# A third buffer of x, a fourth buffer of projection slabs, and an earlier load of the last residual

**Profiler page.** The page is one execution under the profiler, slowest core; times in us unless marked ns, Lnnn a source line. Parts: engine busy times, 40 slices in busy tenths (PEclk is TensorE's granted clock), DMA queues, the critical chain, the costliest instruction groups (busy, mean ns, idle before and its releaser), DMA issues.

```text
span 2655.3 us, 46730 instructions; the slowest of 8 cores (2574.8 to 2655.3 us)
## 1 busy us (share of the span) xinstructions
PE 2155.7 (81%) x15808; PEld 1396.5 (53%) x15808; DVE 1163.8 (44%) x2602; ACT 918.2 (35%) x1674; POOL 567.2 (21%) x584
## 2 busy tenths in 40 slices
PE   4998899888889899599997677667576585879986
PEld 2554444756666676376664454444344354555542
DVE  3554454124234334433773333333233342438788
ACT  4332223435454455353322333333232232422210
POOL 0010000000000000000004333333232333337664
PEclk9999999989999999899998898888888897989998
DMA  7799875677676753999997999999999988999996
GB/s 165 142 147 146 144 127 89 167 171 169 180 163 159 195 159 106 178 151 133 130 160 234 330 331 328 326 315 332 280 309 260 286 260 264 304 290 301 316 334 247
DMA packets 188506, 586.11 MB, mean 221 GB/s; under 512 B 35814, under 2 KB 56870, under 8 KB 175478
## 3 DMA queue, kind: packets, MB, share of 16 engines
q0 software_dynamic: 96672, 239.47, 45.3%
q1 hardware_dynamic: 89302, 335.26, 39.2%
q10 hardware_dynamic: 2304, 8.39, 0.9%
HBM read 582.73 MB, written 235.93 MB: 308 GB/s over the span
## 4 chain that ended last, share of the span: by engine, by line
PE 49%; DMA 28%; issue 7%; DVE 6%; another core or an unknown queue 5%; ACT 2%; POOL 2%; SPq 0%; DVEq 0%; ACTq 0%; POOLq 0%
DMA wr<-wbf 7%; PE pb L468 6%; DMA xg<-x1s,xtok 6%; PE pb L801 5%; PE pb L822 4%; PE pb L632 4%; PE pb L514 4%; PE pb L851 4%; PE pb L524 4%; PE pb L455 4%; DMA ysl<-ysb 4%; DMA wst<-wstd 4%; PE pb L866 3%; DMA yt<-ysl,sl_u 3%
## 5 line engine op out<-in xcount | busy, mean ns | idle before, releaser
L851 PE MATMUL pb<-xT,wr 128*128 128x256 bf16 x2032 | 293.2, 303 | 175.0 <-DMA wr<-wbf 109.7
L1327 DVE COPY ysb<-pb 128x512 f32<-128x512 f32 x381 | 246.0, 686 | 429.3 <-PE pb L866 203.1
L851 PEld LDWEIGHTS pb<-xT,wr 128*128 128x128 bf16 x2032 | 211.0, 107 | 228.2 <-issue 187.8
L1943 POOL DMA_INDIRECT xg<-x1s,xtok x254 | 253.9, 999 | 74.7 <-issue 69.0
L866 PE MATMUL pb<-wr,hT 128*128 128x512 bf16 x1016 | 259.7, 399 | 4.2 <-issue 3.2
L801 PE MATMUL pb<-x1ln_fm,sw_sb 128*128 128x256 bf16 x2048 | 240.9, 276 | 16.7 <-issue 9.2
L1891 POOL DMA_DIRECT2D wbf<-wx x64 | 36.1, 566 | 891.6 <-PE pb L579 459.1
L524 PE MATMUL pb<-xTb,wst 128*128 128x256 bf16 x1536 | 190.3, 281 | 42.2 <-DMA wst<-wstd 38.6
L801 PEld LDWEIGHTS pb<-x1ln_fm,sw_sb 128*128 128x128 bf16 x2048 | 191.2, 99 | 60.9 <-issue 25.4
L839 PE MATMUL pb<-iI128b,xg 128*128 128x128 bf16 x2032 | 139.2, 223 | 102.5 <-DMA xg<-x1s,xtok 86.4
L839 PEld LDWEIGHTS pb<-iI128b,xg 128*128 128x128 bf16 x2032 | 127.8, 100 | 134.8 <-issue 108.5
(11 more groups left out here) (209 smaller groups left out, 2999.2 us busy)
## 6 DMA issues: line engine op xcount, KB each, us to landing
ysl<-ysb SPq DMA_DIRECT2D x254, 512.0 KB
wbf<-wx POOLq DMA_DIRECT2D x64, 1024.0 KB, 26.5
wr<-wbf SPq DMA_DIRECT2D x64, 1024.0 KB, 5.7
wst<-wstd SPq DMA_DIRECT2D x96, 512.0 KB, 5.5
xin<-x_pre SPq DMA_DIRECT2D x24, 1024.0 KB, 12.5
sw_sb<-sw POOLq DMA_DIRECT2D x16, 1024.0 KB, 32.6
xin<-x_own SPq DMA_DIRECT2D x8, 1024.0 KB, 12.7
xres<-x_own SPq DMA_DIRECT2D x16, 512.0 KB, 6.7
```

What stands on the lines that cost most here:

```text
L851: mm = t.matmul(pb[2 + b % 2][:, hc * BT:(hc + 1) * BT], wr[b % NWR][:, kc * EH + hc * 128:kc * EH + hc * 128 + 128], xT[b % 2][:, kc, :], ...
L1327: v.tensor_copy(ysb[b % NYS][:, q // 2, (q % 2) * 512:(q % 2) * 512 + 512], pb[4 + q][:, :]).then_inc(b_ye, 1)
L1943: g.indirect_dma_start(out=xg[b % NXG][:, j, :], out_offset=None, in_=x1s[:, :], in_offset=bass.IndirectOffsetOnAxis(ap=xtok[:, col:col + ...
```

**Starting point.**

| | us |
|---|---|
| median of 3 runs | 2730.22 |
| the three runs | 2657.51, 2730.22, 2818.51 |
| the profiled execution's own time | 2656.88 |
| its span (slowest core) | 2655.3 |
| spans of the 8 cores | 2574.8 to 2655.3 |

**Task.**

```python
x = x + _layernorm(_L0_attn_ref(_layernorm(x), Wq, Wk, Wv, Wo, Wg, bg, Wog))
x = x + _layernorm(_L0_ffn_ref(_layernorm(x), router_w, router_b, w1, b1, w2, b2, sw1, sb1, sw2, sb2))

# attention: 8 heads, DK 128, DV 256
alpha = sigmoid((x @ Wg + bg) / 16)
def step(state, inp):
    qt, kt, vt, at = inp
    state = at[..., None, None] * state + kt[..., None] * vt[:, :, None, :]
    return state, einsum('bhk,bhkv->bhv', qt, state)
return out * sigmoid(x @ Wog) @ Wo

# mixture: 64 experts of width 256, top 8 of each token; 2 shared ones of width 2048
probs = softmax(xf @ router_w + router_b); tw, ti = top_k(probs, 8); tw = tw / sum(tw)
routed = sum over e of cw_e * (silu(xf @ w1[e] + b1[e]) @ w2[e] + b2[e])
shared = sum over s of silu(xf @ sw1[s] + sb1[s]) @ sw2[s] + sb2[s]
return routed + shared
```

**Patch.** x has three buffers in the prefix (the third lies over a tile, Gbf, that the prefix writes only at its end), and a pair's load waits for the pair three before it. Slabs have four buffers in the own part; the fourth lies where an x buffer was, so its first load waits until that one is read. The last chunk's residual goes to a tile of its own, over a value tile that is free by then, and is issued a chunk sooner. b2 and sb2 move behind other tiles that are loaded early, and are loaded after the shared weights.

```diff
--- before.py
+++ after.py
@@ -32,7 +32,7 @@
 NXL = 6
 NYS = 3
 NFC, NGC = 16, 4
-NWS, NMC = 3, 7
+NWS, NMC = 4, 7
 NOH = 8
 NOTOK = float(1 << 20)
 WP = 2080
@@ -146,11 +146,12 @@
     a_ = Strip(A0, A1)
     Wv_sb = a_.take("Wv_sb", [128, 8, H * DV], BF16)
     Wk_sb = a_.take("Wk_sb", [128, 8, H * DK], BF16)
-    wst = [a_.take(f"wst{i}", [128, 8, 256], BF16) for i in range(NWS)]
+    wst = [a_.take(f"wst{i}", [128, 8, 256], BF16) for i in range(NWS - 1)]
     xTb = [a_.take(f"xTb{i}", [128, 8, 256], BF16) for i in range(3)]
     xin = [None, a_.take("xin1", [128, 2, D], F32)]
     xln = [a_.take(f"xln{i}", [128, D], BF16) for i in range(2)]
     A6 = A1 - 4096
+    wst += [nc.alloc_sbuf_tensor_at("wst3", [128, 8, 256], BF16, offset=a_.at)]
     xin[0] = a_.take("xin0", [128, 2, D], F32)
     x1n = [nc.alloc_sbuf_tensor_at(f"x1n{i}", [128, D], BF16, offset=A6 + 2048 * i) for i in range(2)]
 
@@ -159,6 +160,8 @@
     v_tm = [own.take(f"v_tm{i}", [128, H * DV], BF16) for i in range(2)]
     y_sb = [own.take(f"y_sb{i}", [128, D], F32) for i in range(2)]
     xres = own.take("xres", [128, D], F32)
+    xresL = nc.alloc_sbuf_tensor_at("xresL", [128, D], F32,
+                                    offset=A1 + span([128, 16, D], BF16) + span([128, H * DV], BF16))
     ogT = [own.take("ogT0", [128, 16, 256], BF16)]
     qT = own.take("qT", [128, H, 256], BF16)
     kT = own.take("kT", [128, H, 256], BF16)
@@ -176,6 +179,7 @@
     xln += [pre.take(f"xln{i}", [128, D], BF16) for i in range(2, 16)]
     kd = [pre.take(f"kd{i}", [128, H * DK], BF16) for i in range(10)]
     G_sb = pre.take("G_sb", [128, 8, H * DK], F32)
+    xin.append(nc.alloc_sbuf_tensor_at("xin2", [128, 2, D], F32, offset=pre.at))
     Gbf = pre.take("Gbf", [128, 8, H * DK], BF16)
 
     mix = Strip(own.at, SB_END)
@@ -234,12 +238,13 @@
     rb_sb = ffa.take("rb_sb", [1, NE], BF16)
     b1_sb = ffa.take("b1_sb", [64, EH], F32)
     sb1T_sb = ffa.take("sb1T_sb", [128, 16, 2], F32)
-    b2_sb = ffa.take("b2_sb", [64, D], BF16)
-    sb2_sb = ffa.take("sb2_sb", [2, D], BF16)
     ohf = ffa.take("ohf", [64, 128], F32)
     st6 = [ffa.take(f"st6_{i}", [128, 2, 6], F32) for i in range(3)]
     mv = [ffa.take(f"mv_{i}", [128, 2], F32) for i in range(3)]
     rstd = [ffa.take(f"rstd_{i}", [128, 1], F32) for i in range(3)]
+    assert ffa.at <= A1 - 8192
+    b2_sb = ffa.take("b2_sb", [64, D], BF16)
+    sb2_sb = ffa.take("sb2_sb", [2, D], BF16)
 
     x1ln_fm = nc.alloc_sbuf_tensor_at("x1ln_fm", [128, 8, N_OWN], BF16, offset=A1)
     A3 = A1 + span([128, 8, N_OWN], BF16)
@@ -312,8 +317,8 @@
     xo = [ffo.take(f"xo{i}", [128, D], F32) for i in range(3)]
 
     d_ce, d_c0, d_wg, d_wk, d_wv, d_wo, d_sl = (sem(n) for n in ("d_ce", "d_c0", "d_wg", "d_wk", "d_wv", "d_wo", "d_sl"))
-    d_x = [sem(f"d_x{i}") for i in range(2)]
-    d_ws = [sem(f"d_ws{i}") for i in range(NWS)]
+    d_x = [sem(f"d_x{i}") for i in range(3)]
+    d_ws = [sem(f"d_ws{i}") for i in range(NWS - 1)]
     d_xr = sem("d_xr")
     d_st = [sem(f"d_st{i}") for i in range(2)]
     l_st, l_mv, l_ln, l_rs, l_nm, l_x, l_tr, l_fm = (
@@ -339,7 +344,9 @@
     d_xo = [sem(f"d_xo{i}") for i in range(3)]
     d_xg = [sem(f"d_xg{i}") for i in range(NXG)]
     d_yt = [sem(f"d_yt{i}") for i in range(NYT)]
-    d_s0 = [sem(f"d_s0{i}") for i in range(3)]
+    d_s0 = [sem(f"d_s0{i}") for i in range(2)] + [sem("d_ws3_s02")]
+    d_ws += [d_s0[2]]
+    SLABS3 = 12 * (NT // 2) // NWS
     d_y = [sem(f"d_y{i}") for i in range(3)]
     r_zero, r_v, r_tr, r_fm, r_lg, r_lc, r_m, r_rk, r_rkc = (
         sem("r_" + n) for n in ("zero", "v", "tr", "fm", "lg", "lc", "m", "rk", "rkc"))
@@ -365,7 +372,7 @@
         return n % 16 if n < 2 * NPP else n % 2
 
     def xbuf(p):
-        return xin[p % 2] if p < NPP + 3 else xin[1]
+        return xin[p % 3] if p < NPP + 3 else xin[1]
 
     def k_at(b):
 
@@ -823,6 +830,7 @@
                           sw2_sb[:, kc, half * 512:(half + 1) * 512], start=(kc == 0), stop=(ex == 0 and kc == 15))
         if ex == 1:
             t.wait_ge(c_ct, 2)
+            t.wait_ge(d_gc, 16 * NGC)
             t.matmul(pb[6 + half][:, :], cwT[:, ti * 128:(ti + 1) * 128], b2_sb[:, half * 512:(half + 1) * 512],
                      start=False, stop=False)
             mm = t.matmul(pb[6 + half][:, :], iones2b[:, :], sb2_sb[:, half * 512:(half + 1) * 512],
@@ -876,7 +884,7 @@
         t.wait_ge(a_S, 2 * 4 * (NT - 1))
         t.wait_ge(a_og, 4 * NT)
         t.wait_ge(d_fc, 16 * NFC)
-        t.wait_ge(d_gc, 16 * NGC)
+        t.wait_ge(d_gc, 16 * (NGC - 2))
         t.wait_ge(r_zero, 1)
         for n in range(4):
             pe_spot(t, n)
@@ -937,7 +945,7 @@
 
     def vec_stats(v, p):
 
-        v.wait_ge(d_x[p % 2], 16 * (p // 2 + 1))
+        v.wait_ge(d_x[p % 3], 16 * (p // 3 + 1))
         if p >= 2:
             v.wait_ge(l_nm, p - 1)
         for i in range(2):
@@ -1018,6 +1026,8 @@
                 else:
                     v.wait_ge(kg_e, g_at(g - 1) + 16)
                     dst = G_sb if g < NG - 1 else Gbf
+                    if g == NG - 1 and fc == 0 and half == 0:
+                        v.wait_ge(l_x, 2 * (NPP + 3))
                     v.tensor_tensor(dst[:, fc, o], G_sb[:, fc, o], pb[q % 4][:, :], ALU.add).then_inc(kg_e, 1)
 
     def vec_weigh(v, c, quad):
@@ -1087,8 +1097,12 @@
 
     def vec_yadd(v, c):
         v.wait_ge(n_y, c + 1)
-        v.wait_ge(d_xr, 16 * (c + 1))
-        v.tensor_tensor(y_sb[c % 2][:, :], y_sb[c % 2][:, :], xres[:, :], ALU.add).then_inc(n_x1, 1)
+        if c < NT - 1:
+            v.wait_ge(d_xr, 16 * (c + 1))
+            v.tensor_tensor(y_sb[c % 2][:, :], y_sb[c % 2][:, :], xres[:, :], ALU.add).then_inc(n_x1, 1)
+        else:
+            v.wait_ge(d_x[0], 16 * ((NPR + 2) // 3 + 1))
+            v.tensor_tensor(y_sb[c % 2][:, :], y_sb[c % 2][:, :], xresL[:, :], ALU.add).then_inc(n_x1, 1)
 
     def vec_xstats(v, c):
         if c < 0:
@@ -1330,7 +1344,7 @@
         end_steps = 0
         for ti in range(NT):
             a = sacc[ti % 3]
-            v.wait_ge(d_s0[ti % 3], 16 * (ti // 3 + 1))
+            v.wait_ge(d_s0[ti % 3], 16 * (ti // 3 + 1 + (SLABS3 if ti % 3 == 2 else 0)))
             for g in range(4):
                 n = 4 * ti + g
                 v.wait_ge(d_yt[n % NYT], 32 * (n // NYT + 1))
@@ -1731,19 +1745,21 @@
     def sp_pair(y, p):
         if p >= NPP + 3:
             y.wait_ge(l_x, 2 * p)
-        elif p >= 2:
-            y.wait_ge(l_x, 2 * (p - 1))
+        elif p >= 3:
+            y.wait_ge(l_x, 2 * (p - 2))
         if p < NPP:
             src = xpre3[:, P_PRE // 128 - 2 * p - 2:P_PRE // 128 - 2 * p, :]
         else:
             src = xown3[:, 2 * (p - NPP):2 * (p - NPP) + 2, :]
-        y.dma_start(out=xbuf(p)[:, :, :], in_=src).then_inc(d_x[p % 2], 16)
+        y.dma_start(out=xbuf(p)[:, :, :], in_=src).then_inc(d_x[p % 3], 16)
 
     def sp_slab(y, i):
         if i >= 12 * (NT // 2):
             return
         if i >= NWS:
             y.wait_ge(pj_p, slab_of(i - NWS)[1] + 1)
+        elif i == NWS - 1:
+            y.wait_ge(l_x, 2 * (NPP + 1))
         y.dma_start(out=wst[i % NWS][:, :, :], in_=wst3[slab_of(i)[0]]).then_inc(d_ws[i % NWS], 16)
 
     def sp_store(y, c):
@@ -1765,11 +1781,11 @@
         for p in range(2, 20):
             sp_pair(y, p)
         y.wait_ge(d_sl, 16 * 12)
-        for i in range(NWS):
+        for i in range(NWS - 1):
             sp_slab(y, i)
         for p in range(20, NPP + 3):
             sp_pair(y, p)
-        ns = NWS
+        ns = NWS - 1
         while ns < 12:
             sp_slab(y, ns)
             ns += 1
@@ -1790,7 +1806,12 @@
                 ns += 1
             if c:
                 sp_store(y, c - 1)
-                sp_xres(y, c)
+                if c < NT - 1:
+                    sp_xres(y, c)
+            if c == NT - 2:
+                y.wait_ge(l_x, 2 * NPR)
+                y.wait_ge(a_S, 8 * (NT - 2))
+                y.dma_start(out=xresL[:, :], in_=xown3[:, NT - 1, :]).then_inc(d_x[0], 16)
             for i in range(6 if even else 2):
                 sp_slab(y, ns)
                 ns += 1
@@ -1913,8 +1934,6 @@
         g.wait_ge(l_tr, 2 * NPR)
         g.dma_start(out=rw_sb[:, :, :], in_=rows(rw)).then_inc(d_gc, 16)
         g.dma_start(out=rb_sb[:, :], in_=rb[:, :]).then_inc(d_gc, 16)
-        g.dma_start(out=b2_sb[:, :], in_=b2[:, :]).then_inc(d_gc, 16)
-        g.dma_start(out=sb2_sb[:, :], in_=sb2[:, :]).then_inc(d_gc, 16)
         g.wait_ge(pj_p, FILLED)
         for q in range(4):
             pool_shared_w1(g, 0, q)
@@ -1923,6 +1942,9 @@
         g.wait_ge(d_s2, 64)
         for q in range(4):
             g.wait_ge(d_s1[q], 16)
+        g.wait_ge(d_gc, 32)
+        g.dma_start(out=b2_sb[:, :], in_=b2[:, :]).then_inc(d_gc, 16)
+        g.dma_start(out=sb2_sb[:, :], in_=sb2[:, :]).then_inc(d_gc, 16)
         pool_experts(g, NEARLY_PRE + NEARLY_OWN, NE)
 
     def pool_weights(g, b, last):
```

**After the run.** New time over old: 0.9851, so faster.

The changed kernel takes 2614.8 us (median of 4 runs, 2611.58 to 2616.53); before, 2693.86 us is the median of 4 runs, and the ratio is 0.9851, with a 95% interval of 0.9823 to 0.9879: 1.5% faster, some 40 us. (The ratio leaves out the two slow runs of before, 2730.22 and 2818.51 us, 3% and 6% over the fastest; that is why it isn't the quotient of the medians.)

What follows compares the result with a forecast made beforehand. TensorE was taken to bound the kernel before the routed experts, idling mostly for loads; three gains summed to 63 to 72 us, less about 15, giving about 50 to 55 and 2655 us, range 2595 to 2725.

Steps and rivals of the forecast that it cites:

- The own part: Projection slabs: a fourth buffer gives each load one more slab of matmuls, against 38.6 us of waits; minus 28 to 34.
- The prefix: TensorE's 30.0 us behind the gate chain: a third x buffer starts loads one pair sooner; minus 25 to 28.
- The seam: Last residual's load before the shared block, TensorE idle 20.8 us: asked for sooner, about 10 of 21 us count.
- the casts would bind behind it: After the seam: the last 24 weight casts aren't shortened by it, and GpSimd waits for them to about 1395 us.
- The 10 us: Behind the seam: casts finish about 1395 us, only 10 us before TensorE ends its shared blocks, so about 10 count.
- The sum of 63 to 72 us: Whole kernel: the gains of prefix, own part and seam together, 63 to 72 us before the deduction.
- about 15 for contention: Taken off the sum: x and slab loads meeting casts in the queues, and the experts' stage waiting on other transfers.
- within 2%: Whole kernel: outcome within 2% of the time before, chance 0.54, against 0.42 faster by over 2% and 0.04 slower.

**Why the prediction was right, and where it was wrong.**

The main cause of the gain is the fourth slab buffer. With it alone the kernel took 0.9894 of the time before (0.9833 to 0.9954), 28 us on the slowest core where the whole change gave some 40, and the own part took 579.2 us, against 607.9 before and 578.5 with the whole change. The mean over cores of the span fell by 28.8 us with it, and by 29.9 with the whole change on another chip. The rest of the 40 us goes most likely to the third x buffer, which evened out the cores; that rests on two runs of it alone.

- The own part, forecast at minus 28 to 34 us by counting the waits on slabs: right in size, 29.4 us as the mean of the cores. The waits were counted on core 7, though, which had 38.6 us of them where the mean had 31.9, and on that core the own part got 43.4 us shorter (619.3 to 575.9), so the agreement with the mean is in part luck. The way there was a little different. As the mean the waits fell from 31.9 to 11.0 us, by 20.9 and not by nearly all; another 8.2 us came from TensorE being busy for less time (548.1 to 539.9 us), since it ran at its higher clock more of the time: on core 7 a slab matmul (128x256) took 282 ns before and 274 after. The granted clock over the own part was 0.97 before and 0.98 after, as the mean, where 1 is 2.4 GHz throughout and each stretch at 1.2 GHz takes it down. The Trainium skill, "Perfetto Trace Analysis", section Identifying Performance Opportunities, says that the same gap coming back for a stretch of the kernel can mean that there aren't enough buffers. The traces agree: on core 7 there were 21 short waits, 38.6 us in all and none over 5.2, and with the fourth slab buffer alone 9 were left, 18.1 us in all.
- The prefix, forecast at minus 25 to 28 us because a third buffer hides a load of 22.8 us behind a pair of 18 us: this is the step that failed. It took the landing time of an x load as fixed. It isn't: in the stretch where the loads came late (200 to 300 us) the DMA share was already 0.97 before the change, so loads asked for sooner landed later (14.5 instead of 12.2 us as a median, up to 54.9 on the slowest core). As the mean of the cores TensorE was then busy for 99.7 of the 100 us from 200 to 300 instead of 85.1, but for 37.6 of the 50 us from 300 to 350 instead of 49.9: the extra buffer mostly put the wait off. The prefix got 5.8 us shorter as the mean (16.4 on core 7, which the prediction read). With 8 of its 18 expert casts moved out it got another 15.7 us shorter: what was missing was mostly DMA time, held by the casts. The profile before had the share of 0.97 in its table. The Trainium skill, "DMA: Bandwidth & Descriptors", section Queues, rings and completion order, says that each DMA engine takes turns between the queues that have work, packet by packet. The traces don't show the turns, only what would follow from them: casts in one queue lengthen the loads of another.
- What the prediction didn't look at is the other cores. It read core 7, where TensorE's wait in the prefix behind the gate chain (small matmuls that need the normalized x) was 30.0 us; the cores had 14.0 to 30.0. The time is the slowest core's, and there the x buffer gave more than its mean: the latest core reached the own part at 451.4 us before and at 437.9 after, as all cores are now within 10.4 us of each other instead of 22.7. In the runs of the x buffer alone the mean over cores was 3.8 us better and the slowest core about 16, over two runs.
- The seam (from the issue of the shared weights to the first matmul of the shared block), forecast at 10 of 21 us since the casts would bind behind it: wrong, it gave nothing that could be measured. The earlier residual took 8.4 us off the first wait and a wait of 8 us for a tile still being stored stood behind it, so the stretch is 64.3 us where it was 64.7, and with this part alone the kernel took 0.9966 (0.9921 to 1.0011). That the casts bind there was right, and they bind more than said: with that second wait taken away as well, TensorE was done 9.1 us sooner and the experts started 0.7 us sooner. The 10 us were the gap between the landing of the casts, about 1395 us, and an end of the shared blocks taken as 1405; in that trace TensorE starts their last matmul at 1411.3, so the gap was 16 us. But the gap isn't the room: after the casts the experts' rows have yet to be gathered, and on six of the eight cores TensorE already waited for that before the change, for 1.0 to 11.7 us.
- The sum of 63 to 72 us, cut by about 15 for contention, gave 50 to 55, and some 40 us were measured: the cut was the right thought and too small, and it stood in the sum as a lump, where the row that it belonged to was the prefix. The chances had "within 2%" as the likeliest, which it is, and the time of 2614.8 lies in the range of 2595 to 2725, 40 us under the forecast of 2655: that took its level from between the profiled execution of before (2656.88) and its median (2730.22), and the profiled execution was the better level. The range is 130 us wide and holds the 2656.88 us of before as well, so that the time lies in it says little of the mechanism.

**What to carry to other kernels.**

A wait on a load has two cures, and in this kernel the DMA share of the same stretch told which one applied: where it was well under 1 (0.67 over the own part), another buffer started the load sooner and two thirds of the wait went; where it was near 1 (0.97 to 1.02 from 200 to 300 us), another buffer mostly put the wait off, and the traffic beside it had to move. Before taking a single wait off a seam, follow every engine through it to the next wait, as ScalarE here stood ready to wait for a store; and check what else is due at the far end. Read the spread over the cores, not one core: what evens them out can give the slowest core more than the mean.

**What the runs showed of the hardware.**

A plain load of 1 MB into SBUF landed in 6.4 us or in 21.0 us (medians on one core over 160 us of the prefix, the same kernel but for 8 casts moved out), when GpSimd's queue, with its casts from DRAM to DRAM, used 39.4% or 71.4% of the DMA engines' time. Casts are dear in that time: 13.44 MB in GpSimd's queue, nearly all of it casts, took 71.4% of the 16 engines over 160 us, and 11.14 MB in SyncE's took 25.5%, less than half as much per MB. The profile counts a cast of an expert as 1 MB, the bf16 side; the float32 side that it reads is twice that, and how much of the price is this reading isn't shown. Pauses and busy time of TensorE went down together: with 20.9 us less of waits on slabs over the own part, its busy time for the same matmuls was 8.2 us (1.5%) less, at a granted clock of 0.98 instead of 0.97.
